# Stacked query and key parts of a decoder layer: copied within core memory in place of a way through DRAM

### What is the reference?

```python
# stage a
Q, K, V = heads(Wq, bq), heads(Wk, bk), heads(Wv, bv)
scores = einsum('bhid,bhjd->bhij', Q, K) / scale
QJ = einsum('bhid,hde->bhie', tanh(Q), J_attn)
scores = scores + lambda_attn * einsum('bhie,bhje->bhij', QJ, tanh(K))
probs = softmax(where(causal, -inf, scores)); out = einsum('bhij,bhjd->bhid', probs, V)
# the layer
x = x + attn(layernorm(x));  x = x + xattn(layernorm(x), ctx, ctx, mask);  x = x + ffn(layernorm(x))
```

### What was edited?

`store` and `fetch` and the six DRAM tensors between them are removed. In their place `free` waits for the free buffer ahead of the first part, and `spread` copies every part from its hi or lo tile straight into the rows of QA or KA: six copies for each operand, of 64 partitions x 1 KB into 8 partitions x 8 KB. Rows within a half are now ordered by part and then by element (before: by element, then part), for q and k alike. The writers of hi, lo and full wait for 96 counts (six copies) of an operand in place of 48 (three stores), and TensorE waits at a chunk's first tile for these counts in place of `loaded`. The semaphore of the two mask swaps becomes one for each.

```diff
-            def store(s, c, ops):
+            def free(s, c, b):
                 n = c + s.chunks
-                for side, op in ops:
-                    dram = stack[s.name][side == "k"]
-                    first = 3 if op[0] == "t" else 0
-                    parts = ("hi", "lo", "hi") if side == "q" else ("hi", "hi", "lo")
-                    sp.wait_ge(s.p["lo_" + op], n + 1)
-                    for slot, part in enumerate(parts):
-                        sp.dma_start(dram[c, :, first + slot],
-                                     (hi if part == "hi" else lo)[op][:]).then_inc(s.p["w_" + op], 16)
-
-            def fetch(s, c, b):
-                n = c + s.chunks
-                for op in ("q", "k", "tq", "tk") if s.tanh else ("q", "k"):
-                    wait_apart(sp, s.p["w_" + op], 48 * n + 48)
                 wait_apart(sp, s.t["s_t"], 2 * C * (n - 1))
...
-                for dst, src in ((QA[b], stack[s.name][0]), (KA[b], stack[s.name][1])):
-                    for i in range(2):
-                        sp.dma_start(dst[HALF * i:HALF * i + s.rows].rearrange("r s n -> r (s n)"),
-                                     src[c, HD * i:HD * i + HD].rearrange("d p s n -> (d p) (s n)")
-                                     ).then_inc(loaded[b], 16)
+
+            def spread(s, c, b, ops):
+                n = c + s.chunks
+                for side, op in ops:
+                    dst = (QA if side == "q" else KA)[b]
+                    first = 3 if op[0] == "t" else 0
+                    parts = ("hi", "lo", "hi") if side == "q" else ("hi", "hi", "lo")
+                    sp.wait_ge(s.p["lo_" + op], n + 1)
+                    for slot, part in enumerate(parts):
+                        for i in range(2):
+                            at = HALF * i + HD * (first + slot)
+                            sp.dma_start(dst[at:at + HD],
+                                         (hi if part == "hi" else lo)[op][HALF * i:HALF * i + HALF]
+                                         ).then_inc(s.p["w_" + op], 16)
...
                 if w.s and k == 0:
-                    store(w.s, w.c, [("q", "q"), ("k", "k")])
+                    free(w.s, w.c, w.c % 2)
+                    spread(w.s, w.c, w.c % 2, [("q", "q"), ("k", "k")])
                 if w.s and k == 1 and w.s.tanh:
-                    store(w.s, w.c, [("k", "tk"), ("q", "tq")])
-                if w.s and k == 2:
-                    fetch(w.s, w.c, w.c % 2)
+                    spread(w.s, w.c, w.c % 2, [("k", "tk"), ("q", "tq")])
...
-                        pe.wait_ge(loaded[front.buf], 64 * front.loads)
+                        for op in ("q", "k", "tq", "tk") if front.s.tanh else ("q", "k"):
+                            pe.wait_ge(front.s.p["w_" + op], 96 * (front.n // C + 1))
...
             def key_tanh(s, c):
                 act.wait_ge(s.p["pk"], c + 1)
-                wait(act, s.p["w_tk"], 48 * c)
+                wait(act, s.p["w_tk"], 96 * c)
                 nc.scalar.activation(full["tk"][:], PJ0[:], ACT.Tanh, bias=VEC["abk"]).then_inc(s.p["f_tk"], 1)
```

More of the change, by code:

```diff
@@ L291, in build @@
         xrT = full["tq"]
-        stack = {n: (scratch("qstack_" + n, [NC, 2 * HD, parts, SL, C * P], F16),
-                     scratch("kstack_" + n, [NC, 2 * HD, parts, SL, C * P], F16))
-                 for n, parts in (("a", 6), ("b", 3), ("c", 3))}
         XD = scratch("XD", [T, P, D])
@@ L317, in __init__ @@
                 self.p, self.t = proj, att
-        loaded = [sem(f"loaded{i}") for i in range(2)]
         SA = Stage("a", 0, rows=6 * HD, depth=6 * HD, tanh=True, acc=X)
@@ L335, in build @@
         A = {n: sem("all_" + n) for n in "z tr xt xl up ga gh gl dn ev ad w wh ws gate".split()}
-        s_cols, s_swap = sem("s_cols"), sem("s_swap")
+        s_cols, s_swap = sem("s_cols"), {n: sem("s_swap_" + n) for n in "ab"}
         s_sel, s_zb = sem("s_sel"), sem("s_zb")
@@ L459, in swap @@
                         sp.dma_start(SWAPS[n][HALF * r:HALF * r + HALF],
-                                     MASKS[n][HALF - HALF * r:P - HALF * r]).then_inc(s_swap, 16)
+                                     MASKS[n][HALF - HALF * r:P - HALF * r]).then_inc(s_swap[n], 16)
             swap("a", 1)
@@ L776, in _ @@
             pe.matmul(BO[:, 0:P], ones[:], visdiag[:], start=True, stop=True).then_inc(s_vis, 1)
-            pe.wait_ge(s_swap, 32)
+            pe.wait_ge(s_swap["a"], 32)
             stage_loop(SA, None, SB, attend, work)
-            pe.wait_ge(s_swap, 64)
+            pe.wait_ge(s_swap["b"], 32)
             stage_loop(SB, SA, None, attend, work)
@@ L928, in query_high @@
                 n = c + s.chunks
-                wait(act, s.p["w_q"], 48 * n)
+                wait(act, s.p["w_q"], 96 * n)
                 if s.name == "b":
@@ L940, in key_high @@
                 act.wait_ge(s.p["pk"], n + 1)
-                wait(act, s.p["w_k"], 48 * n)
+                wait(act, s.p["w_k"], 96 * n)
                 both(s, n, "k", PJ0[:], **({} if s.name == "c" else {"bias": VEC[s.name + "bk"]}))
@@ L954, in query_bias @@
                 act.wait_ge(s.p["pj"], c + 1)
-                wait(act, s.p["w_tq"], 48 * c)
+                wait(act, s.p["w_tq"], 96 * c)
                 both(s, c, "tq", PJ0[:], scale=VEC["lam"])
@@ L1522, in visible_queries @@
                 pool.wait_ge(s.p["raw"], c + 1)
-                wait(pool, s.p["w_q"], 48 * n)
+                wait(pool, s.p["w_q"], 96 * n)
                 nc.gpsimd.tensor_tensor(full["q"][:].rearrange("p (t n) -> p t n", t=C),
```

### Where does the old version spend its time?

How to read it: one execution, slowest core, us unless ns; L and a number is a source line. 1 busy time by engine, 2 the same in 40 slices (tenths; PEclk the granted TensorE clock), 3 DMA queues, 4 the chain that set the end, 5 groups by cost and what they waited for, 6 DMA issues and landing times. The chain is left out here.

```text
span 1034.8 us, 29126 instructions
## 1 busy us (share of the span) xinstructions
PE 812.7 (79%) x11652; PEld 528.6 (51%) x11652; DVE 586.5 (57%) x1547; ACT 475.6 (46%) x813; POOL 422.1 (41%) x620
## 2 busy tenths in 40 slices
PE   3499999999999999998678999888358428877630
PEld 2255565555656666654445666655236315656530
DVE  3445455566666666553247777674678418766510
ACT  2256455554555555443135555554147228666300
POOL 5333222333333333210664444210087740777775
PEclk9689899999999999999889999998579859989875
DMA  6765457553643333322642222211011332443332
GB/s 185 162 138 112 85 117 146 123 124 79 158 113 109 108 108 109 96 74 68 142 118 71 76 63 63 64 32 43 20 42 46 131 118 69 99 77 41 31 34 26
DMA packets 71982, 93.66 MB, mean 91 GB/s; under 512 B 11760, under 2 KB 62896, under 8 KB 68016
## 3 DMA queue, kind: packets, MB, share of 16 engines
q1 hardware_dynamic: 58576, 80.93, 31.3%
q0 software_dynamic: 12128, 8.86, 6.2%
q10 hardware_dynamic: 1152, 2.10, 0.7%
HBM read 47.19 MB, written 45.12 MB: 89 GB/s over the span
## 5 line engine op out<-in xcount | busy, mean ns | idle before, releaser
L1006 ACT ACTIVATE PR<-BP 128x1024 f32<-128x1024 f32 x192 | 197.7, 1030 | 128.4 <-PE BP L707 128.4
L1287 DVE TENSOR_REDUCE negmax<-BP 128x8 f16<-128x1024 f32 x192 | 230.8, 1220 | 44.1 <-PE BP L688 42.5
L716 PE MATMUL BO<-PR,Vc 128*32 128x128 f32 x3072 | 126.6, 284 | 1.3 <-ACT PR L1006 0.9
L716 PEld LDWEIGHTS BO<-PR,Vc 128*32 128x32 f32 x3072 | 73.8, 111 | 33.2 <-issue 18.3
L1608 POOL DMA_INDIRECT out<-KA,orow x40 | 65.7, 1644 | 56.9 <-issue 51.6
L1320 DVE TENSOR_TENSOR X<-BW,X 128x128 f32<-128x128 f32 x64 | 18.7, 292 | 123.5 <-PE BW L770 123.5
L702 PE MATMUL BP<-QA,KA 64*128 64x128 f16 (+1 forms) x1536 | 78.2, 223 | 10.8 <-DVE negmax L1287 8.5
L1497 POOL TENSOR_SCALAR ve<-mv 128x4 f32<-128x4 f32 x24 | 5.5, 229 | 189.3 <-DVE mv L1186 189.3
L1571 POOL COPY Vc<-arena 128x108 f32<-128x108 f32 x96 | 26.7, 278 | 129.4 <-PE BO L716 83.4
L707 PE MATMUL BP<-SH,SEL 64*128 64x128 f16 x1536 | 76.7, 220 | 2.7 <-issue 2.7
L688 PE MATMUL BP<-KA,QA 64*128 64x128 f16 (+1 forms) x1536 | 77.5, 222 | 1.1 <-DMA KA<-kstack_c 1.1
(11 more groups left out here) (319 smaller groups left out, 1992.1 us busy)
## 6 DMA issues: line engine op xcount, KB each, us to landing
QA<-qstack_a SPq DMA_DIRECT2D x16, 384.0 KB
KA<-kstack_a SPq DMA_DIRECT2D x16, 384.0 KB
XE<-hid SPq DMA_DIRECT2D x8, 650.0 KB, 6.7
arena<-XE SPq DMA_DIRECT2D x7, 650.0 KB, 4.3
KA<-in_w SPq DMA_DIRECT2D x14, 256.0 KB, 4.2
QA<-qstack_b SPq DMA_DIRECT2D x16, 192.0 KB
KA<-kstack_b SPq DMA_DIRECT2D x16, 192.0 KB
QA<-qstack_c SPq DMA_DIRECT2D x16, 192.0 KB
```

The source lines that it names most:

```text
L716: last = pe.matmul(pvT[32 * hh:32 * hh + 32, (g // GS) * P:(g // GS + 1) * P], Vc[tile.par][:, h, :], PR[:, h, :], start=(g % GS == 0), st ...
L1006: nc.scalar.activation(PR[:, SL * u:SL * u + SL, :].rearrange("p h n -> p (h n)"), BP[u][:], ACT.Exp).then_inc(t["e"], 1)
L1287: nc.vector.tensor_reduce(negmax[:, :, SL * u:SL * u + HG], BP[u][:].rearrange("p (i h n) -> p i h n", i=2, h=HG), AX.X, ALU.max, negate=T ...
```

### How long did it take before?

| | before |
|---|---|
| median of three runs | 1032.05 us |
| the profiled execution: its own time | 1036.96 us |
| the profiled execution: span of the trace | 1034.8 us |
| TensorE (PE) busy | 812.7 us, 79% of the span |
| VectorE / ScalarE / GpSimd busy | 586.5 / 475.6 / 422.1 us |
| mean granted TensorE clock | 0.903 |
| HBM read / written | 47.19 / 45.12 MB |
| SP's DMA queue | 58576 packets, 80.93 MB, 31.3% of 16 engines' span |

### What did the forecast say?

The prediction took TensorE to bound the attention stages, with transfers binding only at the start. It summed 1032 + 50 (stage a) + 4 (start) + 6 (stage c) to about 1092 us, range 1034 to 1145 us.

### Did it help?

Run time went up by 7.6%.

The changed kernel took 1112.17 us (median of four runs, 1104.37 to 1114.71) against 1031.76 us before: a ratio of 1.076, 95% interval 1.069 to 1.084. The profiled execution took 1113.88 us with a span of 1111.7 us. Reads of HBM fell from 47.19 to 22.02 MB and writes from 45.12 to 19.96 MB, as meant; the mean granted TensorE clock fell from 0.903 to 0.873.

The account below looks back on a forecast made before the run.

Parts of the forecast that it names:

- DRAM's round trip: Steady chunk of stage a: fetches issued some 26 us before the chunk is used, so removing the round trip buys nothing.
- ScalarE's rewriting of full_tk: Stage a: the rewrite at 11.1 us after the release now waits for 18 copies, 8.3 us late, and TensorE with it.
- The price of a copy: Queue time of a 64 KB copy into eight partitions: between 0.6 and 3.0 us, taken as 1.0 us, an estimate.
- Why a copy is slow: Side estimate for copies: eight partitions reach two ports of about 27 GB/s, 1.2 us a copy, kernel about 1116 us.
- The term that was too small: Stage a: TensorE waits with ScalarE for late tk in six chunks, 50 us.
- Start, stage b, stage c: Start: 24 copies land at 47.4 against 43.6 us, 4 us lost; stage b has slack; stage c may lose 6 us.
- The step on stage c: Stage c: with 12 copies it may lose 6 us.
- The other way out: Copies take 0.6 us each, tk under 2 us late, start gains 4 us, about 1034 us; within 1% given 0.25.

### Why was the prediction right, and which term was too small?

The main cause of the loss (1112.17 against 1031.76 us, 1.069 to 1.084 times) is two things together. The copies into eight neighbouring partitions land slowly, and ScalarE may not rewrite the tiles that they read before they have landed; next in ScalarE's program order stands the exponential that TensorE needs. With the eight destination rows of each copy set apart and nothing else altered, the changed kernel took 1049.32 us; with a second set of the source tiles and nothing else altered, 1051.08 us; with both, 1013.93 us, below the kernel before. Either fault alone thus costs 35 to 37 us over the kernel that has neither, and the two together cost 98 us.

- **That DRAM's round trip was not on the path in a steady chunk** was right as far as waits go: the fetches were issued within 3 us of the release of the buffer, and behind the start TensorE waited for none of them in stage a. With the way through DRAM kept, and its stores held back to the same release, the kernel took 1025.64 us, so the later start alone costs nothing either. Overlooked were four pauses of TensorE in stage a of the kernel before, 6.6 us in all, in which it most likely waited for instructions that came late; none of over 1 us is left in any kernel with the later start.
- **That ScalarE's rewriting of full_tk (the float32 tile of tanh(K)), due 11.1 us after the release of the buffer, would be the place of the loss** was right: its waits for copies came to 67.9 us, seven in all, one of them at the start; TensorE waited 48.9 us for exponentials, close to the 50 us of waiting that were forecast.
- **The price of a copy**, guessed at 1.0 us between 0.6 us for an issue and 3.0 us for a fetch, was close: full_tk started 20.5 us after the release where 19.4 us were forecast. That is 1.06 us a copy with the landing of 2.4 us taken off; by bytes (68 GB/s) it was 0.96 us, while issues came every 0.65 us. The guess lay within bounds that differ by a factor of five, so that it came this close is in part luck.
- **Why a copy is slow** was left to an estimate. With the same eight rows six partitions apart (three in stages b and c) the rate in a chunk of stage a rose to 97 GB/s, the pace of the issue, and packets of 1 KB went from 105 to 46 ns. So it is the neighbouring destination, not the number or the size of the copies, the 1 KB pieces or the eight rows of each. The Trainium skill (SBUF — State Buffer, section on the DMA port swizzle) says that the rate depends on how many ports the partitions reach, four neighbouring partitions sharing one; rows six apart reach more ports than eight neighbours by its table. This case's runs agree in direction. Its 27 GB/s for a port would give 54 GB/s for two; 68 GB/s were measured, with copies going by turns into the two halves of the partitions, and the measurement decides.
- **The term that was too small is stage a**: 50 us for six chunks (8.3 us late each), measured 66.2 us. The lateness was about right, with waits at full_tk of 7.8 to 10.4 us in the six later chunks. What the step left out is the clock. After each wait TensorE's matmuls of one form took 0.63 us in place of 0.40 us, for about ten microseconds in four chunks of the six and for some three and five in the others, so a chunk lost the wait and then more behind it; the granted clock of the stage fell from 0.94 to 0.81, a mean over its levels of 1.2 and 2.4 GHz. TensorE stood idle for 61.5 us of the stage in place of 13.9 us and was busy for 236.1 us in place of 217.5 us: 47.6 and 18.6 us more, together the 66.2 us. Some luck is in how close the sum came. With the way through DRAM and the same later start the stage took 217.4 us, so the slow copies cost it some 80 us; 14 us of that do not show, because the later start also removed the pauses and the slower matmuls behind them, and the forecast had neither the clock nor this gain. Each of these figures is of one profiled execution.
- **Start, stage b, stage c**: forecast 4, 0 and 6 us; measured 5.1, 0.0 and 5.6 us, with 1.4 us more between b and c. At the start the first chunk's last copies landed at 48.0 us, where 47.4 us were forecast. The step on stage c was no more than a guess that came out: ScalarE waits for the copies of k in five chunks there, 0.6 to 1.2 us each and 4.9 us in all. Its longest wait for them, 4.8 us, lies ahead of the stage's first scores.
- **The other way out** (copies as fast as issued, tk under 2 us late, about 1034 us) can be held against the kernel with the rows set apart, whose copies went at the pace of the issue: 1049.32 us, so it was 15 us too low. Even at that pace full_tk starts only 13.4 us after the release, having waited 3.2 to 5.2 us in each of six chunks; TensorE then waits 14.6 us in all and runs at a clock of 0.91, and stage a took 244.7 us where it takes 216.7 us with a second set of tiles as well, which ends these waits. The start gained 2.5 us where 4 us were forecast.

### What carries over to other kernels?

A move that replaces a longer one can be slower if its source tile stays in use for longer: look for the writer that waits for the move to land, and count what lies between its start and that writer. A copy into a few partitions should spread its rows over the partitions (a step in the destination cost nothing here), and tiles that moves read should come in two sets where their writer shares an engine with the critical path. A wait that stops TensorE for some microseconds costs more than its length, as the matmuls behind it run at the lower clock for a while: with the rows set apart, waits of 14.6 us went with a stage a 28 us longer than without them.

### What was unexpected of the hardware?

- A copy of 64 KB within core memory into eight neighbouring partitions went at 68 GB/s with the DMA engines busy for 0.52, and with rows six apart at 97 GB/s with 0.34: the same bytes, pieces and sources.
- Holding the stores back until the buffer is released made the kernel through DRAM faster: 1019.27 to 1026.16 us in four runs, against 1030.03 to 1039.39 us in seven runs of the kernel before (ratio 0.989, 0.982 to 0.995). Stage a fell from 231.4 to 217.4 us in the profiled executions. There, pauses of TensorE that no semaphore explains went from four of over 1 us to none, and the granted clock from 0.94 to 0.98.
- Each of those pauses ended 1.3 to 1.4 us after a late 16 KB transfer of instructions had landed, one that started 9.8 to 11.0 us after a large fetch from DRAM was issued. That the fetches made these transfers late is inferred from the times; no run moves the fetches alone.
